# A macaron mixture-of-experts kernel: first routing for one group, normalising on ScalarE, the skip by D on GpSimd, fp16 second products in the last two phases

## The diff under test

`PRE` (2) replaces the fixed four half-groups that are prepared ahead of the loop. The first feed-forward's first two groups are routed one at a time, which makes five routings. From half-group 2 on, ScalarE normalises with a scale and a bias that VectorE prepares. The diagonal product leaves TensorE; GpSimd multiplies by D and adds to `x` instead. Phases 6 and 7 leave `WIDE`: their `down` uses fp16 high and low parts, which `high` (ScalarE) and `h_parts` (VectorE) make. The half-precision buffer `hs` is laid over `w1f`. All the written orders change: below, the parts of VectorE's and TensorE's that bear on phases 0 and 1.

```diff
-    ROUTED = [(0, 1), (2, 3), (4, 5), (6, 7)]
-    WIDE = {0: (0, 1, 2, 3), ..., 5: (0, 1, 2, 3), 6: (0, 1, 2, 3), 7: (0, 1, 2, 3)}
-    ACT_HIGH = (0, 1, 4, 5, 6, 7, 8, 9, 10, 11, 12, 13, 14, 15)
+    ROUTED = [(0,), (1,), (2, 3), (4, 5), (6, 7)]
+    PRE = 2 * len(ROUTED[0])
+    WIDE = {0: (0, 1, 2, 3), ..., 5: (0, 1, 2, 3)}
+    ACT_HIGH = (0, 2, 3, 4, 5, 6, 7, 8, 9, 10, 11, 12, 13, 14, 15)
-        hs = sb("hs", [P, BUFS, 2, HC * SLOTS], FP16)
+        hs = w1f[:, :, :].rearrange("p e h -> p (e h)").bitcast(FP16).rearrange("p (u a s) -> p u a s", u=BUFS, a=2)
...
@@ SyncE
-            for c in range(4):
+            for c in range(PRE):
                 rows_write(c)
+            xn_turn_dma(2)
             turn_in(0)
+            xn_turn_dma(3)
+            rows_write(2)
+            rows_write(3)
+            turn_in(1)
...
@@ GpSimd
+            def skip_add(a):
+                pool.wait_ge(att_in, 6 * 16)
+                pool.wait_ge(z_ready, a + 1)
+                xs = x[:, tiles_of(a), :]
+                chain.link(nc.gpsimd.tensor_tensor(zd[:, :, :], za[:, :, :], d_row[:, :].unsqueeze(1).broadcast_to([P, CT, C]), ALU.mult))
+                nc.gpsimd.tensor_tensor(xs, xs, zd[:, :, :], ALU.add).then_inc(skipped, 1)
...
             fetch(0, 0)
             fetch(0, 1)
+            ffn_rstd(2)
             fetch(0, 2)
+            ffn_rstd(3)
             fetch(0, 3)
             fetch(1, 0)
...
@@ ScalarE
+            def normalise(tiles, r, shifts, z):
+                for t in range(CT):
+                    last = nc.scalar.activation(z[:, t, :], x[:, tiles.start + t, :], ACT.Identity, bias=shifts[:, t:t + 1],
+                                                scale=r[:, t:t + 1])
+                return last
+
+            def ffn_norm(c):
+                act.wait_ge(shifted, c - PRE + 1)
+                if c >= 2:
+                    wait_halves(act.wait_ge, c - 2)
+                normalise(tiles_of(c), rstd[:, c % 2, :], shift[:, c % 2, :], zf[:, c % 2]).then_inc(normed, 1)
+
+            def att_norm(a):
+                act.wait_ge(shifted_a, a + 1)
+                if a > 0:
+                    act.wait_ge(zt_ready, a)
+                    act.wait_ge(skipped, a)
+                normalise(tiles_of(a), rstd_a[:, a % 2, :], shift_a[:, a % 2, :], za).then_inc(z_ready, 1)
...
+            gelu(58)
+            high(58)
+            gelu(59)
+            high(59)
+            y_copy(28)
...
@@ VectorE: after the first routing (lines with - left out)
+            for k in range(6, ROUNDS):
                 a_round(0, k)
             topk_double(0)
             topk_spread(0)
+            ffn_stats(2)
             w1_low(0)
+            ffn_stats(3)
+            norm_shift(2)
+            att_constants()
+            w1_low(1)
+            norm_shift(3)
+            w1_low(2)
+            xn_low_part(2)
+            w1_low(3)
+            xn_low_part(3)
+            ffn_stats(4)
+            w2_low(0)
+            ffn_stats(5)
+            build(0)
+            softmax_diff(1)
+            build(1)
+            w2_low(1)
+            build(2)
+            softmax_probs(1)
+            build(3)
+            rows_copy(1)
+            norm_shift(4)
+            a_round(1, 0)
+            norm_shift(5)
+            a_round(1, 1)
+            ffn_stats(6)
+            a_round(1, 2)
+            xn_low_part(4)
+            norm_shift(6)
+            a_round(1, 3)
+            ffn_stats(7)
+            a_round(1, 4)
+            xn_low_part(5)
+            a_round(1, 5)
+            a_round(1, 6)
+            y_low_part(0)
+            a_round(1, 7)
+            norm_shift(7)
+            topk_double(1)
+            xn_low_part(6)
             topk_spread(1)
...
@@ VectorE: phases 6 and 7
+            h_parts(48)
+            build(30)
             build(31)
+            h_parts(49)
+            h_parts(50)
...
@@ TensorE
                 for t in range(CT):
                     dst, rows = att_ps[:, t * P:(t + 1) * P], slice(t * P, (t + 1) * P)
-                    nc.tensor.matmul(dst, hseq[:, rows], c_mat[:, :], start=True, stop=False)
-                    last = nc.tensor.matmul(dst, zt[:, a % 2, rows], d_mat[:, :], start=False, stop=True)
+                    last = nc.tensor.matmul(dst, hseq[:, rows], c_mat[:, :], start=True, stop=True)
```

More of the change, by code:

```diff
@@ L713, in _ @@
             tables(ACT.Gelu)
+            w2_high_part(0)
+            w2_high_part(1)
+            w2_high_part(2)
+            w2_high_part(3)
+            ffn_norm(2)
+            xn_high_cast(2)
+            ffn_norm(3)
+            xn_high_cast(3)
+            gelu(0)
+            softmax_exp(1)
+            gelu(1)
+            gelu(2)
+            ffn_norm(4)
             xn_high_cast(4)
-            gelu(0)
+            gelu(3)
+            y_copy(0)
+            ffn_norm(5)
             xn_high_cast(5)
-            gelu(1)
-            y_copy(0)
+            gelu(4)
+            ffn_norm(6)
             xn_high_cast(6)
-            gelu(2)
+            gelu(5)
+            y_copy(1)
+            gelu(6)
             y_high_copy(0)
+            gelu(7)
+            ffn_norm(7)
             xn_high_cast(7)
[L727 to L733, removed]
+            y_copy(2)
             y_high_copy(1)
-            y_copy(2)
-            gelu(6)
-            gelu(7)
+            y_copy(3)
+            softmax_exp(2)
+            y_high_copy(2)
+            y_high_copy(3)
             gelu(8)
-            y_copy(3)
             gelu(9)
-            y_high_copy(2)
+            y_copy(4)
             gelu(10)
-            y_copy(4)
+            att_norm(0)
             gelu(11)
-            y_high_copy(3)
+            zt_copy(0)
+            y_high_copy(4)
+            att_norm(1)
+            bt_make(0)
             gelu(12)
+            zt_copy(1)
+            gelu(13)
             y_copy(5)
-            gelu(13)
+            bt_make(1)
             gelu(14)
+            y_high_copy(5)
+            gelu(15)
             y_copy(6)
-            gelu(15)
-            y_high_copy(4)
-            y_high_copy(5)
+            y_high_copy(6)
             gelu(16)
@@ L890, in _ @@
             gelu(49)
+            gelu(50)
+            high(49)
+            gelu(51)
+            high(50)
             y_high_copy(22)
+            gelu(52)
+            high(51)
+            y_copy(24)
+            gelu(53)
+            high(52)
             y_high_copy(23)
[L894 to L899 removed]
+            high(53)
             y_copy(25)
[L902 removed]
             gelu(54)
+            high(54)
             gelu(55)
+            high(55)
@@ L1273, in _ @@
-            a_round(1, 7)
-            topk_double(1)
+            rows_copy(2)
+            y_low_part(3)
+            a_round(2, 0)
+            a_round(2, 1)
+            a_round(2, 2)
+            x_update(0)
+            a_round(2, 3)
+            att_stats(0)
+            a_round(2, 4)
+            x_update(1)
+            att_norm_shift(0)
+            att_stats(1)
+            a_round(2, 5)
+            y_weigh(4)
+            att_norm_shift(1)
+            a_round(2, 6)
+            y_low_part(4)
@@ new lines, in _ @@
+            att_scan(7)
+            norm_shift(13)
+            ffn_stats(14)
+            att_add(7)
+            y_weigh(17)
+            xn_low_part(12)
+            ffn_stats(15)
+            norm_shift(14)
+            xn_low_part(13)
+            norm_shift(15)
+            xn_low_part(14)
+            y_weigh(18)
+            softmax_diff(6)
+            xn_low_part(15)
+            softmax_diff(7)
+            softmax_probs(4)
+            rows_copy(4)
+            a_round(4, 0)
+            y_weigh(19)
@@ L1413, in _ @@
+            a_round(4, 1)
+            a_round(4, 2)
+            a_round(4, 3)
+            a_round(4, 4)
+            a_round(4, 5)
+            a_round(4, 6)
+            a_round(4, 7)
+            topk_double(4)
             topk_spread(6)
@@ L1672, in _ @@
+            up(4, 1)
+            down(2, 1)
+            up(5, 0)
+            down(3, 0)
+            up(5, 1)
+            down(3, 1)
+            up(6, 0)
+            turn_y(0)
+            up(6, 1)
+            scores(4)
+            down(4, 0)
+            up(7, 0)
+            down(4, 1)
+            up(7, 1)
+            down(5, 0)
+            scores(5)
+            down(5, 1)
+            turn_topk(1)
+            turn_y(1)
+            down(6, 0)
+            down(6, 1)
             scores(6)
-            up(5, 0)
+            down(7, 0)
@@ L1698, in _ @@
             up(9, 1)
-            turn_y(2)
             down(8, 0)
+            scatter(0)
+            down(8, 1)
+            scatter(1)
+            down(9, 0)
             up(10, 0)
-            down(8, 1)
+            down(9, 1)
+            scatter(2)
             up(10, 1)
-            down(9, 0)
+            scatter(3)
             up(11, 0)
-            down(9, 1)
+            down(10, 0)
             up(11, 1)
-            turn_y(3)
```

(138 more changed lines are left out.)

811 lines of the change are left out of this document (368 added, 443 removed).

## The program it belongs to

```python
def ffn(x, gate_w, w1, w2):
    probs = softmax(einsum('BTC,CE->BTE', x, gate_w))
    top_p, top_idx = top_k(transpose(probs, (0, 2, 1)), cap)       # per sequence and expert
    xin = take_along_axis(x[:, None], top_idx[..., None], axis=2)
    h = gelu(einsum('BElC,ECH->BElH', xin, w1))
    y = einsum('BElH,EHC->BElC', h, w2) * top_p[..., None]
    return zeros.at[b_idx, top_idx].add(y)

def attn(x, W_in, b_in, log_A, B_vec, C, D):
    b = (x @ W_in + b_in) * B_vec
    h = linear_scan(a=-exp(log_A), b=b)                            # along T
    return h @ C + x * D

x = x + 0.5 * ffn(layernorm(x), ...)
x = x + attn(layernorm(x), ...)
x = x + 0.5 * ffn(layernorm(x), ...)
```

## Baseline

| what | before |
|---|---|
| median of three runs | 341.16 us |
| profiled execution: its own time, its span | 342.11 us, 340.3 us |
| granted TensorE clock, mean | 0.995 |
| TensorE matmul busy | 284.3 us (84%) |
| VectorE busy | 228.4 us (67%) |
| ScalarE busy | 159.6 us (47%) |
| GpSimd busy | 179.1 us (53%) |
| chain that ended last | TensorE 72%, issue 9%, SyncE's queue 7%, GpSimd 4%, DMA 4% |

### One profiled run, no edit

How to read it: one execution, slowest core, us unless ns; L and a number is a source line. 1 busy time by engine, 2 the same in 40 slices (tenths; PEclk the granted TensorE clock), 3 DMA queues, 4 the chain that set the end, 5 groups by cost and what they waited for, 6 DMA issues and landing times.

```text
span 340.3 us, 6493 instructions
## 1 busy us (share of the span) xinstructions
PE 284.3 (84%) x2338; PEld 242.2 (71%) x2338; DVE 228.4 (67%) x819; ACT 159.6 (47%) x201; POOL 179.1 (53%) x181
## 2 busy tenths in 40 slices
PE   0240019988999999999997798999999999999994
PEld 0240007767878879798886577888888888888884
DVE  5959897878767788779399888788498470111213
ACT  1588404546642551555644213454853263365051
POOL 4700288787217877841020078888634787781140
PEclk9999999999999999999999989999999999999999
DMA  6984026973403345445300022588520363741022
GB/s 209 340 217 122 10 69 143 190 154 87 94 7 80 85 99 75 101 97 128 79 2 2 0 71 71 65 200 192 119 34 25 86 147 77 148 101 40 0 64 62
DMA packets 70495, 33.13 MB, mean 97 GB/s; under 512 B 49600, under 2 KB 66368, under 8 KB 70464
## 3 DMA queue, kind: packets, MB, share of 16 engines
q1 hardware_dynamic: 66368, 24.33, 31.5%
q0 software_dynamic: 4096, 8.40, 10.3%
HBM read 14.88 MB, written 6.29 MB: 62 GB/s over the span
## 4 chain that ended last, share of the span: by engine, by line
PE 72%; issue 9%; SPq 7%; POOL 4%; DMA 4%; ACT 2%; DVE 1%; DVEq 0%; POOLq 0%; ACTq 0%
PE ps L1551 30%; PE ps L1531 22%; PE ps L1573 7%; PE ps L1563 4%; SPq L309 4%; POOL fetched L417 3%; PE ps L1621 3%; PE ps L1622 2%; PE ps L1611 2%; DMA fetched<-rows,places 1%; DMA xin<-fetched 1%; ACT yt L661 1%; DMA rows<-xn 1%; SPq L310 1%; PE ps L1603 1%
## 5 line engine op out<-in xcount | busy, mean ns | idle before, releaser
L417 POOL DMA_INDIRECT fetched<-rows,places x128 | 130.8, 1022 | 90.9 <-DVE places L1099 56.6
L1551 PE MATMUL ps<-hf,w2f 128*128 128x256 f32 x512 | 130.5, 383 | 2.5 <-ACT yt L661 1.4
L1531 PE MATMUL ps<-xin,w1s 128*128 128x256 f16 x768 | 103.8, 277 | 11.4 <-DMA xin<-fetched 11.4
L647 ACT ACTIVATE hf<-ps,gelu_scale 128x1024 f32<-128x1024 f32 x64 | 71.1, 1113 | 75.5 <-PE ps L1531 59.9
L1551 PEld LDWEIGHTS ps<-hf,w2f 128*128 128x128 f32 x512 | 88.7, 190 | 13.2 <-ACT hf L647 2.1
L1531 PEld LDWEIGHTS ps<-xin,w1s 128*128 128x128 f16 x768 | 75.1, 99 | 31.9 <-DMA xin<-fetched 12.0
L1139 DVE TENSOR_TENSOR yf<-ps,top_s 128x512 f32<-128x512 f32 x32 | 22.0, 688 | 37.1 <-PE ps L1563 35.0
L661 ACT ACTIVATE yt<-ps,wide_scale 128x512 f32<-128x512 f32 x32 | 21.9, 684 | 32.8 <-PE ps L1551 32.8
L1573 PEld LDWEIGHTS ps<-ys,onehot 128*128 128x128 f16 x512 | 30.9, 98 | 4.6 <-issue 1.8
L1573 PE MATMUL ps<-ys,onehot 128*128 128x128 f16 x512 | 33.4, 219 | 0.6 <-DVE x L1153 0.5
L1109 DVE TENSOR_SCALAR onehot<-iota,idx_s 128x256 f16<-128x256 f16 x128 | 30.2, 317 | 5.0 <-PE ps L1573 4.9
(11 more groups left out here) (107 smaller groups left out, 281.2 us busy)
## 6 DMA issues: line engine op xcount, KB each, us to landing
rows<-xn SPq DMA_DIRECT2D x16, 256.0 KB, 3.3
w1f<-in_L_ffn_w_dram SPq DMA_DIRECT2D x2, 1024.0 KB, 9.1
fetched<-rows,places POOLq DMA_INDIRECT x128
x<-in_L_attn_x_dram SPq DMA_DIRECT2D x3, 512.0 KB, 8.1
out_dram<-x SPq DMA_DIRECT2D x3, 512.0 KB, 3.2
x<-in_L_attn_x_dram SPq DMA_DIRECT2D x2, 256.0 KB, 3.2
xin<-fetched SPq DMA_TRANSPOSE x32
out_dram<-x SPq DMA_DIRECT2D x2, 256.0 KB, 2.5
```

The lines of the kernel that those rows point to most:

```text
L417: nc.gpsimd.indirect_dma_start(out=fetched[:, k % RING, b, :], out_offset=None, in_=rows_d[p], in_offset=bass.IndirectOffsetOnAxis(ap=plac ...
L647: nc.scalar.activation(hf[:, n % BUFS, :], ps[:, lo:lo + 2, :].rearrange("p a s -> p (a s)"), ACT.Gelu, scale=gelu_scale[:, :]).then_inc(g ...
L1531: last = nc.tensor.matmul(ps[:, 2 * (n % 2) + j, m * SLOTS:(m + 1) * SLOTS], w1s[:, a, e, k4 * P:(k4 + 1) * P], xin[:, n // 2 % RING, :, e ...
L1551: last = nc.tensor.matmul(dst, w2f[:, e, k4, :], hf[:, n % BUFS, slots], start=(k4 == 0), stop=(k4 == HC - 1))
```

## Timing with the edit

New time over old: 1.0212, so slower.

The changed kernel takes 348.5 us (median of four runs, 347.45 to 350.43), beside 340.9 us (median of four) for the kernel before on the same chip. The ratio, which is formed from the executions and not from the two medians, is 1.0212, 95% interval 1.0177 to 1.0248. Executions that the chip made in a slower state are left out of the ratios, which leaves only two for the run with the changed order up to phase 3.

The account below looks back on a forecast made before the run. TensorE was taken to bound the kernel from its first tokens at 50 us, the chain of one routing before that. Sum: 341.2 - 13.4 - 1 + 10 + 2 - 3 = about 336 us, range 326 to 347.

Parts of the forecast that it names:

- work: TensorE, mostly where it is full: no diagonal product (6.9 us) and fp16 `down` in two phases (6.5 us), together -13.4 us.
- start: Head of the kernel: split routing brings the places some 4 us sooner, but TensorE starts at 49 us, only -1.
- hole before phase 1: Between phases 0 and 1: phase 0 fills TensorE to about 76 us, phase 1 starts near 87 us, +10.
- last two phases: Phases 6 and 7: longer latency through ScalarE and VectorE, +2 us.
- all the rest: At 180 to 215 us: the freed engines may shrink the dip, -3 us.
- The strongest way to the other side: Before phase 2: late second routing delays the third, a second hole of some 10 us, 346 us; slower given 0.23 overall.

## Afterwards

### Why the prediction was wrong: it priced the parts and took the order for free

The prediction was 336 us (326 to 347), faster; the kernel took 348.5 us and was 2.1% slower than before.

**The main cause is the new written order of the engines.** The instructions of the kernel before, all four parts undone, in the changed order from about the sixth unit on, took 355.05 us against 341.96: 3.9% slower (interval 3.6 to 4.2). They added 10.2 us of idle time to TensorE, 2.4 of them in phases 1 and 2 and 4.9 in phases 4 and 5, where the changed kernel added 3.1 and 4.1. Put back one at a time in the changed order, every part made the kernel slower still: paired routing, with the head of every order as before, 352.0 us (ratio 1.0289), fp32 second products 352.0 us (1.0292), the skip on TensorE (1.036), normalising on VectorE 359.6 us (1.0519). So in this order no part is the loss, and the four together bring the ratio from 1.0388 to 1.0212. What is not shown is that the order alone would be the loss in every combination: it suits the split routing and the moved helpers, the one part that was tried in the old order, the skip on GpSimd, cost 6.0% there, and all four parts in the old order were not run.

The sum of the prediction, set against TensorE's busy and idle time in the two traces, shows where it went wrong: work -13.4 forecast and -11.8 measured, start -1 and -0.4, hole before phase 1 +10 and +5.2, last two phases +2 and +4.9, all the rest -3 and +7.4. The forecast missed the difference of the spans by 10.7 us, and the last term alone is 10.4 of them. That the hole was priced 4.8 us too high hid as much of the error.

Point by point:

- *TensorE loses 13.4 us of work.* Nearly right: 284.3 us became 272.5, -11.8, and the lower granted clock, 0.985 for 0.995, is in that. After the idle time ahead of phase 1 the clock was 0.56 for 4.9 us, an estimated 2 us. That all of the saving would be time was wrong. Putting the skip back cost 0.9 to 1.5%, 3 to 5 us of its 6.9. The fp16 products saved 6.3 us of work in phases 6 and 7 and 2.9 us of time.
- *TensorE starts 1 us sooner, as SyncE turns half-group 2 first.* Right in kind: places came at 32.8 us instead of 39.3, the first product at 47.3 instead of 50.0. It gained little, as TensorE then waited 2.9 us for tokens of the same phase.
- *Phase 1 starts near 87 us behind its own routing, a hole of 10 us.* The times were right: places at 75.0 us, first product at 86.7. The hole was not: the sum let phase 0 end at 76 us (by its own figures, a start at 49 and 24 us of work, at 73), while in the kernel before phase 1 starts at 80.6. TensorE's idle time in phase 0 grew by 5.2 us, 3.4 to 8.6, and only the last 2.4 us were a wait for phase 1's tokens. With both groups routed together and the other parts kept, phase 1's places were ready at 41.5 us, and still phase 1 started at 89.5 us and 7.7 us were idle, mostly in waits for ScalarE and VectorE. With the old instructions the changed order started phase 1 at 85.5 us with 4.8 us idle. So the order delays phase 1's start, mostly by putting work ahead of it, and adds 1.4 us of idle time there; the rest of the 5.2 does not show without the parts.
- *Latency of the fp16 second products in the last two phases, +2.* Too small: idle time there went from 4.3 to 9.2 us, +4.9. With these products in fp32 again it was 5.7 us, so 3.4 of it are theirs.
- *The freed engines shrink the dip of 180 to 215 us, -3.* **This is the step that failed, with what it stands for.** The prediction credited the rest of the kernel with 3 us from freed engines and charged nothing for its new order; measured were 7.4 us of idle time more. Phase 3, where the dip is, kept 6.2 us of idle time (6.0 before); phases 1 and 2, full before, gained 3.1 us, and phases 4 and 5 gained 4.1. Phases 4 and 5 with unchanged instructions show it: 64.1 us of TensorE work took 64.6 us in the old order and 69.4 us in the new. SyncE's queue stood from 221 to 233.7 us before a half-group that was not ready, with gathered tokens of a later unit behind it, and TensorE waited 2.7 us for tokens and 2.2 us for half-groups. In the changed kernel the queue stood from 221 to 231.3 us at the same place of its order.
- *The strongest way to the other side: a second hole of 10 us before phase 2, 346 us.* The time is near by luck. The third routing did come 12 us later (111.8 us for 99.8), but with the old instructions and paired routing the changed order did that too (109.6), and no hole followed: phases 1 and 2 together gained 3.1 us of idle time. The loss is many stalls of about 1 to 3 us, in four of the six stretches.

The strongest rival was GpSimd's in-order queue. It is real: with the kernel before in its old order and only the skip moved to GpSimd, the time rose to 362.3 us (ratio 1.0598), as a power waited 8.3 us behind gathers and TensorE 7.4 us behind it. Taking the powers off GpSimd gave 9.3 us of that back. But in the changed kernel the same step moved 1.0212 to 1.0177, inside the intervals, so its loss does not hang on these powers. The Trainium skill (PSUM — Partial Sum Buffer, section Engine vs sequencer instructions) calls GpSimd's queue strict FIFO, first in, first out; by that rule a power behind seven gathers waits for all of them, and the trace agrees: the seven, issued about 1.3 us apart, end at 138.03 us, and the power starts at 138.05.

What stays open: which entries of the order lose the time. With phases 4 to 7 in the old order, unchanged instructions ran at 1.0277 instead of 1.0388, so by the times roughly a third of the order's cost lies there and two thirds ahead of it, but by TensorE's idle time 6.0 of 10.2 us do. SyncE's wait is read from a trace and was not removed by itself. Whether a better order of the changed kernel would bring its 11.8 us was not tried. How much the split routing costs in an order that does not drain phase 0 was not tried either.

### What to carry to other kernels

Where each engine follows a hand-written order, the order is a part of the change and needs a term of its own: run the old instructions in the new order and the new instructions in the old one before crediting any part. Here only the first of the two was run in full. Removing work from the bound engine pays only as far as the order keeps that engine fed; ask at each in-order queue, DMA issue included, what stands ahead of the next transfer it needs. Idle time of the bound engine can cost more than itself, as a lower granted clock can follow it. A helper with idle time (GpSimd, 53% busy) is not free if a short operation on a chain stands in its queue.

### What the runs showed of the hardware that was not expected

- A scan of VectorE stretched from 0.68 to 1.69 us while GpSimd's addition of the skip ran. The rows are the scan in the changed kernel and the two engines' timelines in the changed kernel:

```profile
L1117 DVE TENSOR_TENSOR_SCAN hseq<-decay,bt x16: 657/686/1692, 108.6 to 226.7; 128x256 f32<-128x256 f32 x16
```

```profile
108.03 1.28 POOL L429 TENSOR_TENSOR zd<-za,d_row 128x512 f32<-128x512 f32 x1 [1.91 <-ACT za L633]
109.38 1.53 POOL L430 TENSOR_TENSOR x<-x,zd 128x512 f32<-128x512 f32 x1
```

```profile
108.58 2.88 DVE L1117 TENSOR_TENSOR_SCAN hseq<-decay,bt 128x256 f32<-128x256 f32 x2 [0.52 <-ACT bt L680]
```

  The pair took 2.88 us; with the skip back on TensorE the longest of the 16 scans took 0.74 us. The Trainium skill (SBUF — State Buffer, section SBUF: two separate sides) says that a VectorE operation with two SBUF inputs and a GpSimd operation that reads SBUF hold one port pair by turns, each for its whole instruction. The scan reads `decay` and `bt`, both in SBUF, and the trace agrees: the pair ended 0.55 us after GpSimd's addition, less than a scan's own length. Over 16 scans the mean rose from 680 to 977 ns, 4.8 us of VectorE in all.
- The same normalising of a 128x128 tile took 481 ns on ScalarE (scale and bias) and 340 ns on VectorE (median), and yet having it on ScalarE was worth 3.1% in the changed order.
- GpSimd's power of a 128x4 tile took 1.05 us, about as long as the issue of a gather (0.95 us) and not much less than an addition of 128x512 (1.27 us).
